# Split-operand fp32r products for the q/k/v and gate projections of a delta-rule attention layer with two expert layers behind it

### What does this kernel compute?

```python
qkv = x @ Wqkv                       # 256 -> 2*16*128 + 32*128
z = x @ Wz                           # 256 -> 32*128, the gate
a = x @ Wa; b = x @ Wb
mixed = _causal_conv_silu(qkv, conv_w, seq_idx)
q, k, v = jnp.split(mixed, [key_dim, 2 * key_dim], axis=-1)
...
g = -jnp.exp(A_log) * jax.nn.softplus(a + dt_bias)
beta = jax.nn.sigmoid(b)
q = _l2norm(q) * DK ** (-0.5); k = _l2norm(k)
def step(S, inp):
    q_t, k_t, v_t, g_t, b_t, s_t = inp
    S = jnp.where(s_t, 0.0, S)
    S = S * jnp.exp(g_t)[..., None, None]
    kv = jnp.einsum('bhk,bhkv->bhv', k_t, S)
    delta = (v_t - kv) * b_t[..., None]
    S = S + k_t[..., :, None] * delta[..., None, :]
    return S, jnp.einsum('bhk,bhkv->bhv', q_t, S)
...
y = o * jax.nn.silu(zh)
y = y * jax.lax.rsqrt(jnp.mean(y * y, axis=-1, keepdims=True) + EPS) * norm_w
return y.reshape(Bb, Ll, HV * DV) @ Wout
...
x = _layernorm(x + attention(x)); x = _layernorm(x + experts4(x)); x = _layernorm(x + experts8(x))
```

### Which lines change?

- x, the q/k/v weights and the gate weights are split into a high part (a copy to fp32r, on VectorE) and a low part (the difference, on GpSimd): jobs SX once at the start, SA for each weight tile and SZ for the gate weights in each round.
- Jobs C and Z accumulate high by high, low by high and high by low, as single fp32r products. The first head's eight C jobs stay fp32.
- The f16 copy of V, Rh, takes only the chunk that is read (128x256 in place of 128x512).
- rr lies in Ah, y in R, the silu of the gate sz in xT, and several tiles of the start lie in W and yT; some waits change with that. The load of the next gate weights waits for the split instead of for the last gate product.
- The slots of all jobs and chain steps, and of the weight loads, are new; those of the old kinds are left out here.

```diff
+    (("SA", 0, 0), 1, [3, 4]),
+    (("SA", 1, 0), 1, [7, 5]),
+    (("SA", 2, 0), 1, [33, 13]),
+    (("SA", 3, 0), 1, [48, 17]),
+    (("SZ", 0, 0), 0, [18, 9]),
+    (("C", 0, 0), 1, [14, 5, 14, 15, 17, 10]),
...
-LOADS = [("A", 1, 0), ("A", 0, 1), ("A", 2, 2), ("G", 0, 3), ("A", 3, 4), ("Z", 0, 135), ("O", 0, 136)]
+LOADS = [("A", 1, 0), ("A", 0, 1), ("Z", 0, 2), ("A", 2, 3), ("A", 3, 4), ("G", 0, 5), ("O", 0, 136)]
...
+    "SA": [("high", "dve", 0), ("low", "pool", 0)],
+    "SZ": [("high", "dve", 0), ("low", "pool", 0)],
+    "SX": [("high", "dve", 0), ("low", "pool", 0)],
...
-FIRST = C_JOBS + [("A", 0, 0), ("G", 0, 0), ("R", 0, 0), ("R", 0, 1), ("M", 0, 0)] + N_JOBS + PREPARE[0]
-FIRST_SLOTS = [0, 2, 4, 6, 8, 10, 12, 14, 1, 3, 4, 5, 7, 16, 21,
+SX_JOBS = [("SX", k, half) for half in range(2) for k in range(2)]
...
+        xh_, xl_ = own("xh_", [P, KT, T], f32r), own("xl_", [P, KT, T], f32r)
+        ah, al = own("ah", [P, KT, 4, P], f32r), own("al", [P, KT, 4, P], f32r)
+        zh, zl = own("zh", [P, KT, 2 * P], f32r), own("zl", [P, KT, 2 * P], f32r)
+        yT = own("yT", [P, 2, T])
+        W_all = own("W_all", [P, B, 2, 2, P])
+        W = [W_all[:, b, :, :, :] for b in range(B)]
+        early = [W_all[:, b, :, :, :].rearrange("p h c t -> p (h c t)") for b in range(B)]
         wO = own("wO", [P, 2, D])
...
         nw, nws = own("nw", [P, 1]), own("nws", [P, 1])
-        wab = own("wab", [P, KT, 2 * HV])
+        wab = early[3][:, 256:384].rearrange("p (k n) -> p k n", k=KT)
         hb = own("hb", [P, 2, HV])
         cu_i = own("cu_i", [P, NC], i32)
         cu_f = own("cu_f", [P, NC])
-        cnt = own("cnt", [P, 2, S])
+        cnt = early[1].rearrange("p (m t) -> p m t", m=2)
         cntc = own("cntc", [P, 2])
         M0 = own("M0", [P, S])
         M1 = own("M1", [P, P])
-        tmpm = own("tmpm", [P, S])
+        tmpm = early[2][:, 0:S]
         cmask = own("cmask", [P, TAPS - 1, S])
         bad = own("bad", [P, 1])
         flag = own("flag", [P, 1], i32)
-        sz = own("sz", [P, NT, 2 * P])
-        u_ab = sz[:, 0:2, :].rearrange("p n d -> p (n d)").rearrange("p (n h) -> p n h", n=NT)
-        v_ab = sz[:, 2:4, :].rearrange("p n d -> p (n d)").rearrange("p (n h) -> p n h", n=NT)
-        w_ab = own("w_ab", [P, NT, 2 * HV])
+        sz = xT[:, :, :].rearrange("p k t -> p (k t)").rearrange("p (n d) -> p n d", n=NT)
+        u_ab = yT[:, 1, 0:HALF].rearrange("p (n h) -> p n h", n=NT)
+        v_ab = yT[:, 1, HALF:T].rearrange("p (n h) -> p n h", n=NT)
+        w_ab = early[0].rearrange("p (n h) -> p n h", n=NT)
         ea = own("ea", [P, HV])
-        g_tok = own("g_tok", [P, 2, B, HV])
-        G_tok = own("G_tok", [P, NT, HV])
+        g_tok = early[2][:, S:2 * S].rearrange("p (c b h) -> p c b h", c=2, b=B)
+        G_tok = early[3][:, 0:S].rearrange("p (n h) -> p n h", n=NT)
         bias = own("bias", [P, NT, HV])
         bcur = own("bcur", [P, NT, 2])
-        Grow = sz[0:HV, 4:8, :].rearrange("p n d -> p (n d)")
+        Grow = yT[0:HV, 0, :]
...
-        W = [own(f"W{b}", [P, 2, 2, P]) for b in range(B)]
-        rr = [own(f"rr{b}", [P, 2, 2, P], f16) for b in range(B)]
-        y = [own(f"y{b}", [P, 2, 2, P]) for b in range(B)]
+        rr = Ah
+        y = R
         y2 = W
         ss = [own(f"ss{b}", [P, 4]) for b in range(B)]
         rs = [own(f"rs{b}", [P, 4]) for b in range(B)]
-        yT = own("yT", [P, 2, T])
         eps_q = own("eps_q", [P, 1])
...
+            if part != "first":
+                split = next(n for n, (job, _, _) in enumerate(JOBS) if job[0] == "SZ")
+                TURN[part][split, 0] = max(turn for (n, late), turn in TURN[part].items()
+                                           if JOBS[n][0][0] == "Z" and JOBS[n][1] < 0 and not late)
...
                     if kind == "A":
                         for r in range(2):
                             sp.wait_ge(mix_done[r], i * 4 + t + 1)
+                        if not first(i):
+                            sp.wait_ge(a_low[t], i)
                         apart(sp)
                         load_A(i + 1, t)
                     elif kind == "G":
@@ -464,9 +487,7 @@
                         apart(sp)
                         load_G(i + 1)
                     elif kind == "Z":
-                        r, m = bank(max(turn for (n, late), turn in TURN[part].items() if JOBS[n][0][0] == "Z"
-                                        and JOBS[n][1] == Z_LAST and not late), body)
-                        sp.wait_ge(pj_full[r], m + 1)
+                        sp.wait_ge(z_low, i + 1)
                         apart(sp)
                         load_Z(i + 1)
...
+                    if kind == "SX":
+                        of = slice(hf * HALF, (hf + 1) * HALF)
+                        pool.wait_ge(x_high, 2 * hf + t + 1)
+                        nc.gpsimd.tensor_tensor(xl_[:, t, of], xT[:, t, of], xh_[:, t, of], ALU.subtract).then_inc(x_low, 1)
+                    elif kind == "SA":
+                        pool.wait_ge(a_high[t], i)
+                        nc.gpsimd.tensor_tensor(al[:, :, t, :], wA[:, :, t, :], ah[:, :, t, :],
+                                                ALU.subtract).then_inc(a_low[t], 1)
+                    elif kind == "SZ":
+                        pool.wait_ge(z_high, i + 1)
+                        nc.gpsimd.tensor_tensor(zl[:, :, :], wZ[:, :, :], zh[:, :, :], ALU.subtract).then_inc(z_low, 1)
+                    elif kind == "N":
...
                         if first(i):
-                            act.wait_ge(G_out, 16)
+                            act.wait_ge(x_low, 4)
                         else:
                             act.wait_ge(dve_step[t], dve_at("O", i - 1))
                         nc.scalar.activation(sz[:, 2 * t:2 * t + 2, :].rearrange("p n d -> p (n d)"), PJ[r][:, :],
@@ -645,19 +677,20 @@
                         act.wait_ge(pj_full[r], m + 1)
                         if not first(i):
                             act.wait_ge(pe_step[t], pe_at(("W0", 1), i - 1))
-                        nc.scalar.copy(Rh[t][:, :, :, :].rearrange("p a c t -> p (a c t)"), PJ[r][:, :]).then_inc(
-                            r_done[t], 1)
+                        nc.scalar.copy(Rh[t][:, :, 0, :], PJ[r][:, :].rearrange(
+                            "p (a c t) -> p a c t", a=2, c=2)[:, :, 0, :]).then_inc(r_done[t], 1)
                     elif name == "float16":
                         act.wait_ge(diag_done[t], i * 2 + 2)
                         if not first(i):
-                            act.wait_ge(pe_step[t], pe_at(("AT", LEVELS - 1), i - 1))
+                            act.wait_ge(pe_step[t], pe_at(("CO", 1), i - 1))
                             act.wait_ge(pool_step[t], pool_at("T0", i - 1))
...
                         if not first(i):
-                            act.wait_ge(dve_step[t], dve_at(("AW", 1), i - 1))
+                            act.wait_ge(pe_step[t], pe_at("YT", i - 1))
+                            act.wait_ge(pool_step[t], pool_at("O", i - 1))
                         nc.scalar.copy(R[t][:, :, :, :].rearrange("p a c t -> p (a c t)"), PJ[r][:, :]).then_inc(
                             pj_free[r], 1)
@@ -692,6 +725,10 @@
                         act.wait_ge(pe_step[b], pe_at(st, i))
                         if st[1] == 0 and not first(i):
                             act.wait_ge(dve_step[b], dve_at("SS", i - 1))
+                        elif st[1] == 0:
+                            act.wait_ge(G_out, 16)
+                            act.wait_ge(masks_done, 1)
                         nc.scalar.copy(W[b][:, :, st[1], :], PS[b][:, 0:2 * P].rearrange("p (h t) -> p h t", h=2)).then_inc(
                             act_step[b], 1)
                     elif st == "YT":
@@ -700,6 +737,9 @@
                         act.wait_ge(pe_step[b], pe_at(st, i))
                         if not first(i):
                             act.wait_ge(acc_chain[b], i * 2)
+                        else:
+                            act.wait_ge(G_out, 16)
                         nc.scalar.activation(yT[:, :, b * S:(b + 1) * S],
                                              PS[b][:, :].rearrange("p (h t) -> p h t", h=2), ACT.Copy,
                                              scale=nws[:, 0:1]).then_inc(act_step[b], 1)
...
-                    if kind in ("A", "G", "R", "M"):
+                    if kind == "SX":
+                        of = slice(hf * HALF, (hf + 1) * HALF)
+                        dve.wait_ge(xt_done[hf], 2)
+                        nc.vector.tensor_copy(xh_[:, t, of], xT[:, t, of]).then_inc(x_high, 1)
+                    elif kind == "SA":
+                        dve.wait_ge(wA_in[t], i * 32 + 32)
+                        for h in range(2):
+                            dve.wait_ge(tap_done[h], i * 4 + t - 3)
+                        nc.vector.tensor_copy(ah[:, :, t, :], wA[:, :, t, :]).then_inc(a_high[t], 1)
+                    elif kind == "SZ":
```

(60 more changed lines are left out.)

### What did one profiled run look like?

One profiled execution on the slowest core, in us unless ns is written; L12 is line 12 of the kernel. 1 busy time (PEld: TensorE's weight loads), 2 busy tenths in 40 slices (PEclk: granted clock), 3 DMA queues, 4 the chain that ended last, 5 costly groups with the idle time before them and its releaser, 6 DMA issues. The chain is left out here.

```text
span 1335.1 us, 30075 instructions
## 1 busy us (share of the span) xinstructions
PE 1253.4 (94%) x10092; PEld 956.5 (72%) x10092; DVE 1019.5 (76%) x2157; ACT 951.5 (71%) x1759; POOL 576.6 (43%) x686
## 2 busy tenths in 40 slices
PE   3679999999999999999999999999999878989996
PEld 2246777777777777777777777777777767778885
DVE  6657888888888888888888888888888755553334
ACT  1479898888898888888888989888888623231211
POOL 3254555554555545564546555555455321011110
PEclk8789999999999999999999999999999998979999
DMA  3110101010101011020101010101010002001100
GB/s 94 48 37 13 45 22 44 21 43 20 43 20 43 21 42 49 14 63 15 49 16 47 20 43 20 43 20 43 20 43 11 13 4 80 0 16 48 47 31 32
DMA packets 52474, 44.84 MB, mean 34 GB/s; under 512 B 14256, under 2 KB 48048, under 8 KB 52432
## 3 DMA queue, kind: packets, MB, share of 16 engines
q1 hardware_dynamic: 51456, 44.20, 10.9%
q10 hardware_dynamic: 976, 0.10, 0.1%
HBM read 43.11 MB, written 1.18 MB: 33 GB/s over the span
## 5 line engine op out<-in xcount | busy, mean ns | idle before, releaser
L850 DVE SCALAR_TENSOR_TENSOR cv<-PJ,cw,cv 128x510 f32<-128x510 f32 (+2 forms) x384 | 284.9, 743 | 26.1 <-ACT cv L600 18.0
L930 PE MATMUL PJ<-xT,wA 128*128 128x512 f32 x512 | 248.7, 609 | 1.3 <-issue 0.8
L685 ACT CAST both<-PS 128x512 f16<-128x512 f32 x320 | 183.9, 586 | 57.6 <-PE PS L1016 55.2
L867 DVE TENSOR_TENSOR Zn<-PS,lev 128x256 f16<-128x256 f32 x384 | 157.7, 418 | 54.7 <-PE PS L1005 51.6
L930 PEld LDWEIGHTS PJ<-xT,wA 128*128 128x128 f32 x512 | 93.6, 193 | 83.0 <-issue 79.1
L517 POOL TENSOR_TENSOR KQ<-KQ,ln 128x512 f32<-128x512 f32 x64 | 81.5, 1273 | 155.1 <-ACT ln L630 155.1
L830 DVE TENSOR_TENSOR AP<-PJ,Ex 128x512 f32<-128x512 f32 (+1 forms) x256 | 129.5, 548 | 23.6 <-PE PJ L967 19.6
L562 POOL TENSOR_TENSOR W<-y 128x512 f32<-128x512 f32 x64 | 66.7, 1042 | 183.6 <-DVE y L889 183.6
L981 PE MATMUL PJ<-wO,yT 128*128 128x256 f32 x512 | 138.0, 393 | 0.0
L1205 ACT ACTIVATE sg<-PJ 128x512 f32<-128x512 f32 x48 | 28.7, 598 | 142.6 <-PE PS L1415 112.8
L1016 PE MATMUL PS<-both,Zn 128*128 128x64 f16 x1536 | 127.2, 193 | 0.8 <-DVE Zn L867 0.8
(11 more groups left out here) (173 smaller groups left out, 3012.7 us busy)
## 6 DMA issues: line engine op xcount, KB each, us to landing
Gb<-g_rows SPq DMA_DIRECT2D x32, 512.0 KB, 4.6
wA<-in_L_attn_Wqkv SPq DMA_DIRECT2D x64, 128.0 KB, 2.2
wZ<-in_L_attn_Wz SPq DMA_DIRECT2D x16, 256.0 KB, 4.2
wO<-in_L_attn_Wout SPq DMA_DIRECT2D x16, 256.0 KB, 2.7
wg<-in_L_ffn_Wg SPq DMA_DIRECT2D x8, 256.0 KB, 3.0
wu<-in_L_ffn_Wu SPq DMA_DIRECT2D x8, 256.0 KB, 3.4
wd<-in_L_ffn_Wd SPq DMA_DIRECT2D x8, 256.0 KB, 2.7
acc<-in_x SPq DMA_DIRECT2D x2, 512.0 KB, 4.7
```

What stands on the lines that cost most here:

```text
L685: nc.scalar.copy(new_columns(both[b], st[1]), PS[b][:, :].rearrange("p (x b w) -> p x b w", x=2, w=1 << st[1])).then_inc(act_step[b], 1)
L850: nc.vector.scalar_tensor_tensor(cv[hf][:, :, s:S], src, cw[:, t, TAPS - 1 - s:TAPS - s], cv[hf][:, :, s:S], ALU.mult, ALU.add).then_inc(p ...
L867: nc.vector.tensor_tensor(parted(Zn[:, b, n - 1, :, :], n, 0), packed(PS[b][:, 0:4 * H], n), mask.to_broadcast((P, 4, H >> n, 1 << n)), AL ...
L930: last = nc.tensor.matmul(PJ[r][:, :], wA[:, k, t, :], xT[:, k, hf * HALF:(hf + 1) * HALF], start=(k == 0), stop=(k == KT - 1))
```

### How long did it take before?

| what | value |
|---|---|
| median of the runs | 1337.94 us |
| the profiled execution's own time | 1337.08 us |
| its span in the profile | 1335.1 us |
| TensorE (PE) busy | 1253.4 us (94%) |
| VectorE (DVE) busy | 1019.5 us (76%) |
| ScalarE (ACT) busy | 951.5 us (71%) |
| GpSimd (POOL) busy | 576.6 us (43%) |
| mean granted TensorE clock | 0.978 |

### Faster or slower?

The kernel now needs 3.0% less time.

The changed kernel takes 1297.61 us (median; 1296.66 to 1299.65) against 1338.36 us for the kernel before in the same comparison. The ratio is 0.9695, with a 95% interval of 0.9675 to 0.9715: 40.7 us faster.

A forecast was written before the change was run, and what follows sets the result against it. The prediction took TensorE to bound the steady rounds until another engine filled: 1338 us, less 82 for cheaper jobs, plus 11 for waits and 2 for splitting x, gives 1269 us, range 1252 to 1300.

The forecast's parts named there:

- TensorE sets the time of the sixteen attention rounds: Steady rounds, 400 to 700 us: TensorE busy for all 300 us, so removing its time shortens them until another engine is full.
- What a job saves: TensorE's projection jobs: 0.44 us less for each of 120 q/k/v jobs, 0.45 us for each of 64 gate jobs, 82 us.
- 5.3 us: Each attention round: TensorE time forecast to fall by this much, from 63.2 to 57.9 us.
- The new price: Split projection jobs: 1.36 us each, from the expert stage's twelve fp32r products of 512 columns in 2.72 us, 0.227 us each.
- half of 0.227 us: Gate job: price taken for each of twelve 256-column products, making 1.36 us a job if weight loads stay hidden.
- The old price: fp32 projection jobs before the change: 1.80 us for one q/k/v job and 1.81 us for one gate job.
- 11 us for new waits: Sixteen rounds: 0.7 us a round lost to waits, as VectorE and TensorE would be nearly level.
- 2 us for splitting x at the start: Start of the kernel: splitting x was taken to add 2 us.
- the 2.5 us forecast: VectorE in each round: five added high halves were to cost about 2.5 us.
- 57.6 of 57.9 us: Each round after the change: VectorE's work forecast at 57.6 us against TensorE's 57.9 us, nearly level.
- Jobs of 1.36 us: Split q/k/v and gate jobs on TensorE: each forecast to take 1.36 us.
- the stream's price: Projection jobs priced from the expert stage's run of fp32r products: 1.36 us in place of 1.80 us for q/k/v.

### Why the gain was 41 us and not 69 us

**What bounds the rounds.** The prediction said that TensorE sets the time of the sixteen attention rounds, where it was busy for all of 300 us, so that time taken from it shortens them. That was right. With the fp32 products alone put back (the splits, the shared tiles and the new orders kept) the kernel took 1353.4 us, 55.8 us more than the changed kernel's 1297.6 us. With the splits of later weights cut to 8 of 128 (or 256) columns it took 1297.8 us, no change, though that took only 9 us of work from VectorE in all, beside 45 us from GpSimd. And from 300 to 900 us TensorE waits for nothing in the changed kernel.

**What a job saves: the step that missed.** The prediction took 0.44 us from each of 120 q/k/v jobs and 0.45 us from each of 64 gate jobs, 82 us in all. Averaged start to start over four rounds of each trace, a q/k/v job went from 1.75 to 1.465 us, and a gate job from 1.78 to 1.51 us: 0.29 and 0.27 us, or 3.35 us a round where 5.3 us were forecast. That is about 51 us. The run with the fp32 products put back gives 56 us, since fp32 jobs are dearer between their new neighbours: 1.78 and 1.79 us, so that the split jobs save 0.32 and 0.275 us against them. The prediction was thus 26 us too high in this term. Three readings made the 82 us; the first two account for 22 of the 26 us, the third for the rest:

- The new price came from the middle of a long run of products, twelve in 2.72 us. A job among short f16 products pays again when it begins: its first two products of 512 columns take 0.55 us, the next two 0.46 us. The extra for the first product is 75 ns on average in q/k/v jobs with fp32r. With fp32 it is 35 ns in the order before and 66 ns in the new one.
- The gate's product has 256 columns, and half of 0.227 us was taken for it. It takes 120 ns, not 113. An fp32r product of 512 columns takes 230 ns, so about 10 ns of each do not shrink with the columns (an estimate from these two), and there are twelve of them in a job.
- The old price was read from one job of each kind, 1.80 and 1.81 us, which were dear ones; the averages are 1.75 and 1.78 us.

**The waits and the rest.** The prediction took 11 us for new waits, because VectorE and TensorE would be nearly level, and 2 us for splitting x at the start. 13 us is also that by which the kernel with fp32 products and everything else of the change exceeds the one before (1353.4 against 1340.5 us), but that the two agree is luck. The waits did not come: the profile of the changed kernel has no wait of TensorE in the rounds. VectorE's high copies cost 2.2 us a round, near the 2.5 us forecast, but it was not level with TensorE: it is busy for about 56 us of a round of 60.5 us (93%), where 57.6 of 57.9 us had been forecast. What cost time instead were the new orders, 8 us alone in the kernel before (1348.3 against 1340.5 us), and the start, 4 us longer. The orders cost it on TensorE itself, without a wait: in the kernel before they lengthen an fp32 q/k/v job from 1.75 to 1.78 us and the round from 63.4 to 64.05 us.

**How far the mechanism reaches.** With two of the three products TensorE had 5.6 us a round less to do and the round fell by 1.9 us only, to 58.6 us (1270.4 us, a single run). Small waits on VectorE, ScalarE and GpSimd take over there. Jobs of 1.36 us, as forecast, would have taken another 1.4 us from the round of the changed kernel (eight times 0.105 and four times 0.15 us), down to about 59.1 us, close to that 58.6 us. So some of these waits might have shown; that was not tried.

**The main cause.** The changed kernel is 41 us faster because TensorE, which sets the rounds, does a q/k/v projection job in 1.465 us and a gate job in 1.51 us, where fp32 jobs in the same places take 1.78 and 1.79 us; that is worth 56 us. The order, the start and the rest of the change give 13 us of it back. (56 - 13 is 43 us and not 41, since the kernel before took 1340.5 us beside those runs and 1338.4 us beside the changed kernel.)

The Trainium skill, "TensorE: Matmul & The Clock Gate", section "Back-to-back issue gap", gives columns / 2.4 + 2.5 ns for an isolated gap at full clock, about 216 ns for 512 columns. A record of an fp32 product of 512 columns took 429 ns here, close to twice that, but an fp32r product took 230 ns and lies above it; the measurement decides.

### What carries over to other kernels?

Take the price of a replaced job from start to start over several of its own instances, with its own neighbours and its own width; the middle of a long run of the same product leaves out what a job pays when it begins, and halving the columns doesn't halve the price. Three fp32r products in place of one fp32 product saved 15 to 18% of a job here (1.79 to 1.51 us and 1.78 to 1.465 us), not the 24% that the stream's price (1.36 of 1.80 us) stood for. An order of jobs has a price even where no engine waits: the same jobs in other places, in the kernel before, took 0.6 us a round more. In a kernel whose engines each work through one fixed list, a helper job has to stand behind its load and well ahead of its use in every list: in two runs where it stood too late or too early, TensorE waited 11 and 7 us a round for one kind of result.

### What did the runs show of the hardware?

VectorE's high copies (float32 in SBUF to fp32r in SBUF) did not run beside GpSimd's tensor instructions; they ended only after these. Of the 60 copies of weight tiles, 44 take 282 to 296 ns, and 16 take 0.6 to 1.05 us; these 16 are just those that began while a GpSimd instruction of over 0.3 us was under way, and none of the 44 did. In all 16 the copy ends 0.15 us behind the end of that instruction. One of them in the timeline, VectorE first, then GpSimd:

```profile
277.05 1.05 DVE L852 CAST ah<-wA 128x256 fp32r<-128x256 f32 x1
278.02 0.47 DVE L872 SCALAR_TENSOR_TENSOR acc<-PJ,rs,acc 128x256 f32<-128x256 f32 x1
```

```profile
276.67 1.28 POOL L549 TENSOR_TENSOR KQ<-KQ,ln 128x512 f32<-128x512 f32 x1 [1.04 <-ACT ln L662]
278.18 0.74 POOL L532 TENSOR_TENSOR al<-wA,ah 128x256 fp32r<-128x256 f32 x1 [0.23 <-DVE ah L852]
```

The copy begins at 277.05 us and ends at 278.10 us, 0.15 us behind the end of GpSimd's product at 277.95 us. The width hardly matters then. In the run with narrow splits, 15 copies of 16 columns met GpSimd in the same way. 14 of them still took 0.91 to 0.97 us and one 0.48 us, where the others took 0.16 to 0.18 us. Nor is it the type: in the run with fp32 products, copies from float32 to float32 met GpSimd likewise and took 1.03 to 1.08 us in 14 of 17 cases. The kernel's time hardly hangs on it, as TensorE waited for nothing from 300 to 900 us.

The Trainium skill says in "GPSIMD Engine Reference", section "8. Key points", that GpSimd shares its SBUF interfaces with VectorE, with contention for VectorE instructions in a 2-port perf mode or with two inputs in SBUF. This case's trace agrees as far as the contention goes, by the 16 copies of 60; a copy has one input, and no row shows in which mode it ran.
